# Attention in a four-layer fused kernel: late bias, two mask products a block given to DVE, projection in another bank, and more filler products on TensorE

### What does this kernel compute?

```python
qkv = layernorm(x) @ Wqkv + bqkv           # 16 heads of 8
scores = einsum('bhid,bhjd->bhij', q, k) * 8 ** -0.5
band = abs(i - j) <= 64
attn = softmax(where(band, scores, -big), axis=-1)
out = einsum('bhij,bhjd->bhid', attn, v) @ Wout + bout
x = x + layernorm(out)
```

### What was edited?

1. The wait for the bias row (`bias_in`) moves from ahead of the first natural scores to the first projection.
2. Units 2 and 6 of each block have no mask product. DVE adds the mask and takes the maximum in one instruction for each head (`tensor_tensor_reduce`, two of 256 columns where one reduction of 512 stood).
3. The maxima are held in two buffers, and GpSimd makes the bf16 parts, behind the selects of a block.
4. The projection writes the spare half of the bank MISC, and the transposes and copies around it are put at other units of the step. Its slots in the ring of three go.
5. One filler product of 512 columns a unit in the last two steps of the attention. In the expert layer, 13 fillers at the start, 3 after every second group of transposes, and 8 and 3 in `route`, ahead of its two waits.

```diff
+    ON_DVE = (2, 6)
-        nm = a.sb("neg_max", [P, 2, 3, NP])
+        masked = a.sb("masked", [P, 2, 2, 2 * P], BF16)
+        nm = a.sb("neg_max", [P, 2, 2, 3, NP])
...
@@ gpsimd
+                def parts(w):
+                    g.wait_ge(sn_free, NU * w + NU)
+                    t = nm[:, w % 2]
+                    high = lambda k: t[:, :, k, :].bitcast(BF16).rearrange("p r (h b) -> p r h b", b=2)[:, :, :, 1]
+                    nc.gpsimd.tensor_tensor(t[:, :, 1, :], t[:, :, 0, :], high(0), ALU.subtract).then_inc(nch, 1)
+                    g.wait_ge(nch, 2 * w + 1)
+                    nc.gpsimd.tensor_tensor(t[:, :, 2, :], t[:, :, 1, :], high(1), ALU.subtract).then_inc(nch, 1)
...
+                    if w + 2 < NW:
+                        parts(w + 2)
...
@@ vector, maxima
+                    if m in ON_DVE:
+                        if w >= 1:
+                            dve.wait_ge(sn_free, NU * (w - 1) + m + 1)
+                        for i in range(2):
+                            last = v.tensor_tensor_reduce(out=masked[:, ON_DVE.index(m), i, :], in0=psum[:, SN + n % 3, 256 * i:256 * i + 256], in1=mask[:, :], scale=-1.0, scalar=3.0e38,
+                                                          op0=ALU.add, op1=ALU.min, accum_out=nm[:, w % 2, r, 0, j + i:j + i + 1])
+                        last.then_inc(sn_free, 1)
+                        return
...
-                        if m == 1 and s >= 3:
+                        if m == 7 and s >= 3:
                             with_bias(s - 3)
...
@@ scalar
-                        if m == 2 and s >= 3:
+                        if m == 3 and s >= 3:
                             take_y(s - 3)
-                        if m == 6 and s >= 1:
-                            take_attn(s - 1)
+                        if m == 0 and s >= 2:
+                            take_attn(s - 2)
...
@@ tensor
-                    slot_free(pe, n)
-                    nc.tensor.matmul(psum[:, SN + n % 3, :].rearrange("p (i k) -> p i k", i=2), c["identb"][:, :], mask[:, :].unsqueeze(1).broadcast_to([P, 2, 2 * P]), start=True, stop=False)
+                    if n >= 3:
+                        pe.wait_ge(sn_free, n - 2)
+                    if m not in ON_DVE:
+                        nc.tensor.matmul(psum[:, SN + n % 3, :].rearrange("p (i k) -> p i k", i=2), c["identb"][:, :], mask[:, :].unsqueeze(1).broadcast_to([P, 2, 2 * P]), start=True, stop=False)
...
+                    else:
+                        pe.wait_ge(sn_free, NU * NW)
+                        keep_warm(1, SN + m % 3)
...
                 def project(t):
-                    n = proj_unit(t)
-                    slot_free(pe, n)
                     pe.wait_ge(at_ready, t + 2)
+                    pe.wait_ge(mt_ready, min(t + 5, NW))
+                    if t == 0:
+                        pe.wait_ge(bias_in, 16)
                     col = 64 + P * t
-                    nc.tensor.matmul(psum[:, SN + n % 3, 0:P], ones[:, 0:P], bias_rows[:, :], start=True, stop=False)
-                    nc.tensor.matmul(psum[:, SN + n % 3, 0:P], a_t[:, col:col + P], wout[:, :], start=False, stop=True).then_inc(sn_done, 1)
+                    nc.tensor.matmul(psum[:, MISC, P:2 * P], ones[:, 0:P], bias_rows[:, :], start=True, stop=False)
+                    nc.tensor.matmul(psum[:, MISC, P:2 * P], a_t[:, col:col + P], wout[:, :], start=False, stop=True).then_inc(proj_done, 1)
...
                 pe.wait_ge(rows_in, 96)
-                pe.wait_ge(bias_in, 16)
                 pe.wait_ge(pv_zeroed, 1)
...
-                        if m == 1 and s >= 3:
+                        if m == 3 and s >= 3:
                             project(s - 3)
-                        if m == 4 and s >= 1:
+                        if m == 5 and s >= 1:
                             values_nat(s - 1)
-                        if m == 6 and s >= 1:
+                        if m == 7 and s >= 1:
                             attn_t(s - 1)
...
@@ the expert layer, tensor
+                keep_warm(13)
                 for ch in range(4):
...
+                    if ch % 2 == 1:
+                        keep_warm(3)
...
                     for kind in range(2):
+                        keep_warm((8, 3)[kind])
                         pe.wait_ge(oh_ready, 2 * n + kind + 1)
```

More of the change, by code:

```diff
@@ L214, in attention @@
         sn_done, sn_free, nch, mt_done, mt_ready = (a.sem(k) for k in ("sn_psum", "sn_free", "neg_max_chain", "mt_psum", "mt_ready"))
+        proj_done = a.sem("proj_psum")
         nm_in = [a.sem(f"nm_in_{k}") for k in range(2)]
@@ L223, in nat_unit @@
         def nat_unit(w, m):
[L224 to L239, removed]
+            return NU * w + m
         with nc.Block() as block:
@@ L300, in _ @@
                 ch.up(nc.gpsimd.affine_select(out=mask[:, :], in_=mask[:, :], compare_op=ALU.is_ge, fill=NEG, base=P, pattern=[[-1, 2 * P]], channel_multiplier=1))
+                def parts(w):
[5 more added lines that the diff above has]
+                    nc.gpsimd.tensor_tensor(t[:, :, 2, :], t[:, :, 1, :], high(1), ALU.subtract).then_inc(nch, 1)
+                parts(0)
+                parts(1)
                 for w in range(NW):
@@ L343, in maxima @@
                     n = nat_unit(w, m)
-                    if m == 0 and w >= 1:
-                        dve.wait_ge(mt_done, w)
+                    if m == 0 and w >= 2:
+                        dve.wait_ge(mt_done, w - 1)
                     dve.wait_ge(sn_done, n + 1)
                     r, j = head(other(m), 0)
[L348 to L355, removed]
+                    if m in ON_DVE:
[6 more added lines that the diff above has]
+                        return
+                    v.tensor_reduce(nm[:, w % 2, r, 0, j:j + 2], psum[:, SN + n % 3, :].rearrange("p (i k) -> p i k", i=2), AX_X, ALU.max, negate=True).then_inc(sn_free, 1)
                 def norm(w):
@@ L399, in _ @@
                         maxima(w, m)
-                    parts(w)
                 for s in range(NW):
@@ L408, in _ @@
                             norm(s - 1)
-                    if s + 2 < NW:
-                        parts(s + 2)
                     if s == NW - 2:
@@ L511, in take_y @@
                 def take_y(t):
-                    n = proj_unit(t)
-                    act.wait_ge(sn_done, n + 1)
-                    nc.scalar.copy(y[:, t, :], psum[:, SN + n % 3, 0:P]).then_inc(y_ready, 1)
+                    act.wait_ge(proj_done, t + 1)
+                    nc.scalar.copy(y[:, t, :], psum[:, MISC, P:2 * P]).then_inc(y_ready, 1)
                 take_maxima(0)
@@ L524, in _ @@
                             take_values(s - 1)
-                        if m == 2 and s >= 3:
+                        if m == 3 and s >= 3:
                             take_y(s - 3)
-                        if m == 6 and s >= 1:
-                            take_attn(s - 1)
+                        if m == 0 and s >= 2:
+                            take_attn(s - 2)
                     if s == NW - 2:
                         ln_y.root(act, 0, 12, 0)
+                take_attn(NW - 2)
                 take_values(NW - 1)
@@ L541, in _, with keep_warm @@
             def _(pe):
-                def keep_warm(n):
+                def keep_warm(n, bank=5):
                     for _ in range(n):
-                        nc.tensor.matmul(psum[:, 5, :].rearrange("p (k n) -> p k n", k=4), c["identb"][:, :], c["identb"][:, :].unsqueeze(1).broadcast_to([P, 4, P]), start=True, stop=True)
+                        nc.tensor.matmul(psum[:, bank, :].rearrange("p (k n) -> p k n", k=4), c["identb"][:, :], c["identb"][:, :].unsqueeze(1).broadcast_to([P, 4, P]), start=True, stop=True)
                 def transposes(ch):
@@ L585, in natural @@
                     rows = slice(64 * r, 64 * r + PARTS)
-                    return nc.tensor.matmul(psum[:, SN + n % 3, 256 * i:256 * i + 256], qs[rows, j, w * P:w * P + P], ks[rows, j, w * P:w * P + 2 * P], start=False, stop=(i == 1))
+                    return nc.tensor.matmul(psum[:, SN + n % 3, 256 * i:256 * i + 256], qs[rows, j, w * P:w * P + P], ks[rows, j, w * P:w * P + 2 * P], start=(m in ON_DVE), stop=(m in ON_DVE or i == 1))
                 def open_transposed(w, m):
@@ L635, in maxima_t @@
                         pe.wait_ge(at_ready, w - 2)
-                    nc.tensor.transpose(misc_bf, nm[:, :, :, :].rearrange("p r k h -> p (r k h)").bitcast(BF16).rearrange("p (n b) -> p n b", b=2)[:, :, 1], c["identb"][:, :]).then_inc(mt_done, 1)
+                    nc.tensor.transpose(misc_bf, nm[:, w % 2, :, :, :].rearrange("p r k h -> p (r k h)").bitcast(BF16).rearrange("p (n b) -> p n b", b=2)[:, :, 1], c["identb"][:, :]).then_inc(mt_done, 1)
                 def values_nat(w):
@@ L640, in values_nat @@
                     pe.wait_ge(mt_ready, min(w + 3, NW))
+                    if w >= 2:
+                        pe.wait_ge(y_ready, w - 1)
                     for g in range(NG):
```

(4 more changed lines are left out.)

### What did one profiled run look like?

One profiled execution on the slowest core, in us unless ns is written; L12 is line 12 of the kernel. 1 busy time (PEld: TensorE's weight loads), 2 busy tenths in 40 slices (PEclk: granted clock), 3 DMA queues, 4 the chain that ended last, 5 costly groups with the idle time before them and its releaser, 6 DMA issues. The chain is left out here.

```text
span 847.4 us, 17741 instructions
## 1 busy us (share of the span) xinstructions
PE 665.3 (79%) x7348; PEld 380.4 (45%) x7348; DVE 488.3 (58%) x1088; ACT 362.7 (43%) x626; POOL 332.2 (39%) x324
## 2 busy tenths in 40 slices
PE   4618888888878389968974687079998988999995
PEld 2302444444444289867874334033333344444442
DVE  6505566666654533343315576969999973505255
ACT  3500455555555653342424752265445536424320
POOL 3000444444445200000002344129989964965530
PEclk9955999999995569987987799579999999999998
DMA  4555300000000554000000820000000000000000
GB/s 85 84 80 70 65 3 3 3 3 3 3 3 1 211 105 101 4 3 2 4 5 11 332 39 1 0 0 0 1 0 1 1 0 2 0 1 2 12 12 25
DMA packets 16659, 27.16 MB, mean 32 GB/s; under 512 B 3507, under 2 KB 13684, under 8 KB 15556
## 3 DMA queue, kind: packets, MB, share of 16 engines
q1 hardware_dynamic: 15662, 25.82, 13.2%
q10 hardware_dynamic: 918, 0.21, 0.1%
HBM read 18.11 MB, written 1.05 MB: 23 GB/s over the span
## 5 line engine op out<-in xcount | busy, mean ns | idle before, releaser
L348 DVE TENSOR_REDUCE at_neg_max<-at_psum 128x2 f32<-128x512 f32 x136 | 89.5, 686 | 70.2 <-PE at_psum L586 65.6
L304 POOL TENSOR_SCALAR_AFFINE_SELECT at_exp<-at_exp 128x512 f32<-128x512 f32 x68 | 45.4, 668 | 179.2 <-ACT at_exp L489 179.1
L489 ACT ACTIVATE at_exp<-at_psum 128x512 f32<-128x512 f32 x136 | 80.8, 602 | 80.8 <-PE at_psum L599 79.0
L1559 POOL TENSOR_TENSOR all_phi_b<-all_phi_b,mo_work 128x512 f32<-128x512 f32 x56 | 71.1, 1269 | 43.3 <-ACT mo_work L1765 38.6
L580 PE MATMUL at_psum<-at_mask,all_ident_bf 128*128 128x512 bf16 x136 | 56.1, 413 | 31.4 <-issue 20.1
L1580 PE MATMUL all_psum<-all_phi,mo_xt 128*128 128x512 f32 x128 | 67.1, 651 | 7.3 <-ACT mo_work L1747 5.6
L815 POOL TENSOR_TENSOR all_x<-all_x,ff_x_blocks 128x512 f32<-128x512 f32 x3 | 3.9, 1291 | 171.2 <-ACT ff_x_blocks L1006 171.2
L1529 POOL TENSOR_TENSOR mo_work<-mo_work,mo_max 128x1024 f32<-128x1024 f32 x32 | 61.2, 1912 | 22.1 <-DVE mo_max L1821 22.1
L1613 PE MATMUL all_psum<-mo_xt,all_phi_centred 128*128 128x512 f32 x128 | 65.4, 591 | 0.0
L1666 PE MATMUL all_psum<-mo_work,mo_y_slots 128*128 128x512 f32 x128 | 62.5, 595 | 1.8 <-DVE mo_work L1869 1.8
L1765 ACT ACTIVATE mo_work<-all_psum 128x512 f32<-128x512 f32 x64 | 37.7, 601 | 60.6 <-PE all_psum L1613 60.5
(11 more groups left out here) (341 smaller groups left out, 1294.4 us busy)
## 6 DMA issues: line engine op xcount, KB each, us to landing
all_expert_w<-in_expert_w SPq DMA_DIRECT2D x1, 4096.0 KB, 18.2
ff_b_up<-in_b_up SPq DMA_DIRECT2D x1, 2048.0 KB, 9.7
ff_a_up<-in_a_up SPq DMA_DIRECT2D x1, 2048.0 KB, 18.9
ff_w_down<-in_w_down SPq DMA_DIRECT2D x2, 1024.0 KB, 21.4
ff_b_up<-in_b_down SPq DMA_DIRECT2D x2, 512.0 KB
ff_b_up<-in_a_down SPq DMA_DIRECT2D x2, 512.0 KB
all_phi<-in_phi SPq DMA_DIRECT2D x1, 1024.0 KB, 7.3
all_phi_b<-in_phi_b SPq DMA_DIRECT2D x1, 1024.0 KB, 9.3
```

The lines of the kernel that those rows point to most:

```text
L348: v.tensor_reduce(nm[:, r, 0, j:j + 2], psum[:, SN + n % 3, :].rearrange("p (i k) -> p i k", i=2), AX_X, ALU.max, negate=True).then_inc(sn ...
L489: nc.scalar.activation(e[:, m // 2, 2 * (m % 2):2 * (m % 2) + 2, :, :].rearrange("p h j q -> p (h j q)"), psum[:, ST + n % 3, :], ACT.Exp, ...
L1559: nc.gpsimd.tensor_tensor(tot[:, ch % 2, :], first, ec[:, ch % 2, j, :], ALU.add).then_inc(added, 1)
```

### How fast was the old version?

| What | Value |
| --- | --- |
| median of 3 runs | 841.96 us (840.02 to 847.08) |
| the profiled execution's own time | 849.46 us |
| its span | 847.4 us |
| PE busy | 665.3 us (79%) |
| DVE busy | 488.3 us (58%) |
| ACT busy | 362.7 us (43%) |
| POOL busy | 332.2 us (39%) |
| L580 mask product, 136 times | 56.1 us, mean 413 ns |
| L348 row maxima on DVE, 136 times | 89.5 us, mean 686 ns |
| PE clock granted, 45 to 60 us (PE idle) | 0.50 |
| PE clock granted, 62 to 87 us (first maxima) | 0.54 |
| PE clock granted, 105 to 247 us (loop) | 1.00 |
| PE clock granted, 247 to 277 us (last blocks) | 0.59 |
| DMA moved, 25 to 60 us | 80 to 85 GB/s |

### Faster or slower?

The edit saved 4.3% of the run time.

The changed kernel takes 804.99 us in the median of 4 runs (804.24 to 810.23), the kernel before 841.4 us beside it. The ratio is 0.957, with a 95% interval of 0.951 to 0.963: faster, by 36.4 us. The traced spans are 847.4 and 808.4 us, 39.0 apart.

A forecast was written before the change was run, and what follows sets the result against it. The prediction took TensorE to set the attention's pace, standing idle ahead of its loop. Its terms, 19 + 6 + 16 + 2 + 5 = 48 us off 842, gave 794 us, range 778 to 814.

The forecast's parts named there:

- The start: Ahead of the attention's loop: TensorE's idle 20.15 us up to 61.13 shrinks by 18 to 20 us, summed as 19.
- The first maxima: Ahead of the loop: first maxima with second fillers took 27.2 us, mostly at half clock; 5 to 7 us go.
- The loop, by parts: Attention loop: mask products and two waits go from each block, GpSimd's parts add a wait; net 1.3 us a block.
- two mask products: Each loop block: two mask products of 0.39 us leave TensorE, about 0.32 us of each counting.
- two waits: Each loop block: TensorE's waits for the normalized values, 0.68 us, and for the projection's bank, 0.62 us, go.
- GpSimd's late parts: Each loop block: GpSimd makes the parts only after its last select, about 0.6 us of new wait for the maxima.
- The step that failed: Start and loop: first maxima need only the first group of stacks; the loop's 15 blocks then gain 16 us.
- The last blocks and the expert layer: Fillers give perhaps 2 us net in the last two blocks; warm expert layer 3 to 5, second routing about 1.
- The forecast's way to the slow side: GpSimd's parts cost 3 us more a block, late landing, fillers cost 9 us: about 848 us; slower by over 1%: 0.02.
- the late landing: Ahead of the loop, in the slow case: the first group of stacks lands with the second near 60 us.
- The loop's own term: Attention loop: net 1.3 us over 15 blocks, 20 us at best, taken as 16 because new waits will form.

### Why was the prediction right, and where it missed?

The forecast was 794 us, 778 to 814, and the kernel takes 805. The direction was right, and so was the size of the two large gains, at the start and in the loop. The loop's size came out partly by luck, as shown below. The sum was 48 us, the traces give 39.0 and the medians 36.4.

**The main cause of the measured gain** is the new order of TensorE's transposes and ScalarE's copies, with the projection out of the maxima's ring and a second buffer for the maxima. Alone, on the kernel before, these take 842.9 to 823.9 us (ratio 0.974, 0.968 to 0.981), and a block of the loop from 11.05 to 9.19 us, where the whole change has 9.18. How this divides among the three was not run. The second is the late wait for the bias row: alone 841.1 to 831.8 us (0.986, 0.980 to 0.991). The product of the two ratios is 0.960, the whole change has 0.957.

**The start.** The forecast said that the idle 20 us ahead of the first scores were the wait for the bias row, and that 18 to 20 us would go, since the first group of stacks lands near 41 to 43 us. The mechanism holds: the first mask product moved from 61.13 to 42.56 us, and with this part alone to 41.03. In the changed kernel with all masks on TensorE it waited for the last transfer of that group until 41.27 us. But the size belongs to one trace. In a second trace of the kernel before it stood at 57.53 us, and in the changed kernel with the early bias at 53.27, for the stacks ahead of the row move at 80 to 100 GB/s. The forecast took the one traced execution (849.46 us) as the kernel of 842.

**The first maxima.** The forecast gave 5 to 7 us, since TensorE comes warm from its fillers. It was 4.4 (27.2 to 22.9): the granted clock was 0.94 from 45 to 50 us and 0.50 from 50 to 60, and TensorE was busy for 3.02 of the 5 us up to 50. It waits there for the maxima on DVE, at last 1.77 us until their parts are made.

**The loop, by parts.** The forecast for a block was 0.64 us for two mask products, 0.68 and 0.62 for two waits, and 0.6 back for GpSimd's late parts: 1.3 net. Measured it is 1.87, in another make-up. The masks are worth 0.21 us (9.39 with all on TensorE against 9.18): over ten blocks TensorE is busy 0.54 us less a block without the two products, but idle 0.32 more. A product taken from a queue that next waits for something else is gained only in part. GpSimd's parts cost 0.21 (8.97 with them on DVE). The two cancel, and the new order, bank and buffer are worth 1.86 (11.05 to 9.19). TensorE's idle time gives 1.38 of that: two more waits of 0.3 and 0.2 us went with the two that the forecast named, and one of 0.4 stayed. The other 0.47 is busy time, with the same products; the runs do not say why.

**The step that failed** is the one that took the loop as the same loop, only earlier. The forecast made the first scores wait for the first group of stacks alone, which is right, and did not ask what the rest of the stacks would do to a loop that starts 23 us sooner. They are on their way until about 91 us. The small transfers that carry the maxima took 14.8 and 11.1 us from issue (57.88 and 75.45) to the scores' start (72.68 and 86.57), where in the steady loop one issued at 164.40 holds up nothing in the next step, 6.2 us later. TensorE idled for 1.19 and 3.09 us, and its clock was at half from about 80 to 94 us. The loop took 141.1 us. With the new order, bank and buffer alone, where a block is as long and the loop starts at 88.76 us, it takes 134.7: 6.5 us less. The old loop, with the late bias alone, loses 6.1 (165.4 against 159.3), and there nothing but the start differs. On this the Trainium skill, DMA: Bandwidth & Descriptors, section "Issuing engines are not separate DMA queues", says that transfers started by different engines run on the same 16 DMA engines and interleave. The trace agrees: these were issued by ScalarE, and took longer while SyncE's were moved.

**The last blocks and the expert layer.** The forecast gave 2 and 5 us for the fillers. The last blocks got 1.4 us longer (34.7 to 36.1), though the granted clock rose from 0.57 to 0.83. It is not the fillers that cost this: without them the changed kernel takes 37.0 us there, at a clock of 0.59, so sixteen fillers gave 0.9 us back. What costs is a term that the forecast did not have, the new order, bank and buffer themselves: with these alone, and no new filler, the last blocks take 36.5 us. The expert layer took 181.8 and 182.2 us. The forecast read a window of 25 us with a mean clock of 0.73 as if all of it ran slow. Cut finer, the kernel before shows:

```profile
300.00:304.00 4.00, 1.57 (x9) 1.39 (x8) 2.19 (x14) 0.92 (x2) 0.00 (x0) 0.50 0.97 202
304.00:307.00 3.00, 2.20 (x12) 1.47 (x14) 1.74 (x8) 2.21 (x4) 0.00 (x0) 0.50 0.87 180
307.00:320.00 13.00, 13.00 (x214) 13.00 (x212) 4.15 (x6) 6.84 (x13) 0.00 (x0) 0.87 0.03 10
```

The gather, which is the work that TensorE bounds, starts at 306.1 us, and the clock comes back by itself soon after; it took 30.6 us before and 29.6 after. Over five traces without these fillers the expert layer takes 179.0 to 183.3 us, over four with them 179.3 to 182.2: no gain is seen. Without any new filler the median is 809.4 us against 805.0, with overlapping intervals (0.960 to 0.967 and 0.951 to 0.963). What all the fillers together are worth stays open; the stretches show 0.9 us, not the 7 of the forecast.

The forecast's way to the slow side does not add up either. It took 45 us off the gain for 3 us more in each of 15 blocks, which are 45 by themselves, so its 848 us leave out the 19 us of the late landing that it names beside them.

Term by term, forecast and trace: 19 and 18.6, 6 and 4.4, 16 and 18.2, 2 and -1.4, 5 and -0.3, and -0.4 in the layers behind. The loop's own term came out near by luck: its block got 1.87 us shorter instead of the 1.3 forecast, and the backlog took that surplus away.

### What carries over to other kernels?

When a wait ahead of a loop is taken away, list the transfers that it let finish, and find where the earlier loop meets them: here a small transfer that the loop waits for took 11 to 15 us beside a queue of large ones, and at most 6.2 without them. Price a product taken off a busy engine by the wait that follows it on the same engine. First see which waits end last in a block; moving those apart by a unit, one product into a bank of its own, and the maxima into a second buffer was worth 1.86 us of 11.05 here, with no work removed. Then look at the end of the loop, where the same moves cost 1.8 us. And cut a window until its clock is 0.5 or 1.0 before a gain is read from its mean.

### What did the runs show of the hardware?

The landing of one small transfer behind about 3 MB on the same queue was not steady. In the four traces with an early bias the row is issued at the same time, within 0.1 us, and TensorE's idle time behind it ends at 53.27, 57.53, 60.86 and 61.13 us.

GpSimd and DVE hold each other up. DVE's subtraction of 128x16 for the parts takes 0.17 to 0.18 us while GpSimd is idle, and 0.64 and 0.55 beside its selects. The first line is of the kernel before (min/median/max ns), the second fence of the kernel after, near the end of the attention:

```profile
L353 DVE TENSOR_TENSOR at_neg_max<-at_neg_max x17: 174/641/642, 70.6 to 249.1; 128x16 f32<-128x16 f32 x17
```

```profile
228.73 2.51 DVE L419 TENSOR_TENSOR all_x<-all_x,at_xn 128x128 f32<-128x128 f32 x12
...
229.11 2.63 POOL L302 TENSOR_SCALAR_AFFINE_SELECT at_exp<-at_exp 128x512 f32<-128x512 f32 x1 [1.82 <-ACT at_exp L487]
231.70 0.63 POOL L304 TENSOR_SCALAR_AFFINE_SELECT at_exp<-at_exp 128x512 f32<-128x512 f32 x1
232.38 0.62 PE L630 MATMUL at_psum<-at_exp,at_v_and_one 128*9 128x128 f32 x16 [3.16 <-POOL at_exp L304]
```

Twelve additions with two inputs on DVE stretch one select from 0.64 to 2.63 us, and TensorE waits 3.16 us for it and the next one. In the code these additions are needed only by the expert layer. The kernel before has the same: one select of 2.93 us at 267.15. The Trainium skill, GPSIMD Engine Reference, section "1. Specifications", says that GpSimd's SBUF interfaces are shared with VectorE, with contention from DVE instructions that have two SBUF inputs; both readings agree. The same subtraction on GpSimd takes 0.22 us, less than DVE needed beside the selects, and still the block is 0.21 us longer, since on GpSimd it stands behind the last two selects.
